# A graph layer on one core: vector pairs multiplied in turned form, vector matrices in two row halves, row statistics on ScalarE

### What is the reference?

```python
out0 = (einsum('eu,ev,uvw->ew', x0, y0, w000) + INV_SQRT3 * einsum('euk,evk,uvw->ew', x1, y1, w110)) / sqrt(fan0)
out1 = (einsum('eu,evk,uvw->ewk', x0, y1, w011) + einsum('euk,ev,uvw->ewk', x1, y0, w101)) / sqrt(fan1)
# x0, x1 of h; y0, y1 of a; 64 scalars, 32 vectors
return x + h + merge(out0 + x0 @ lu0 / sqrt(64), out1 + einsum('euk,uv->evk', x1, lu1) / sqrt(32))
```

### What was edited?

- The three components' pair products of vectors (`w110`) are formed in turned form, pairs on partitions, by GpSimd from a broadcast load `h1b` of the turned `h` and a repeated, transposed `a`; they are not added over the components, but each is a chunk sum of its own (24 instead of 8, with no transpose).
- T101 and T011 are made together, each from 64 rows of the TensorE array (weights and operands in partitions 0 to 63 and 64 to 127), one half of the output rows at a time, in two PSUM banks.
- All products of vectors are added over the two kinds by GpSimd; VectorE reduces them one block later; results are stored one block later.
- In the first stage ScalarE makes the row statistics instead of VectorE, one conversion is dropped, placing the windows comes after list 1, normalizing and table blocks begin earlier, and turned vectors are stored to DRAM as well.
- In the second stage products run two groups ahead instead of three, and a bounds check of a loaded index is dropped.

```diff
@@ -56,7 +56,7 @@
     NJ = -(-NG // P)
     NSLOT = 8
     NPART = 2
-    AHEAD = 3
...
@@ -75,13 +75,19 @@
     HC = 16
     VA = M0 - 2 * HC
     VF = 16
-    NTC = NC - HC
+    NTC = C0 - HC
+
+    UL = P // M1
+    QC = 3 * C1
+    NSUM = HC + QC + NTC
+    HM = M1 // 2
     NQ = NTC // TQ
     assert 2 * M0 == P and NQ * TQ == NTC and VA % (2 * TQ) == 0 and VF % (2 * TQ) == 0
 
     table = nc.dram_tensor("table", (N, TW), f32, kind="Internal").ap()
     h_dram = nc.dram_tensor("h_dram", (N, D), f32, kind="Internal").ap()
     h0t_dram = nc.dram_tensor("h0t_dram", (NB, M0, B), f32, kind="Internal").ap()
...
@@ -196,9 +201,7 @@
         mask_ps = pconst[:, MASK0:MASK0 + T * NCOMBO]
         psS = early.enter_context(nc.psum_tensor("list_sums", [P, 2, 512], f32))
 
-        FIRST_RELU = 3
-
-        LATE = 3
+        FIRST_RELU = 1
 
         def relus_after(i):
             return [b for b in range(NB) if FIRST_RELU + b // 2 == i]
@@ -207,7 +210,7 @@
 
         def turned_after(i):
 
-            return [b for b in range(NB - LATE) if 4 + b * (NL - 4) // (NB - LATE) == i]
+            return [b for b in range(NB) if 2 + b * (NL - 2) // NB == i]
 
         def added_after(i):
 
...
@@ -275,6 +278,8 @@
                     slot = b % 2
                     sp.wait_ge(s["hT_copied"], 2 * b + 2)
                     sp.dma_start(h0t_dram[b, :, :], hT[:, slot, :]).then_inc(h0T_stored[slot], 16)
+                    for k in range(3):
+                        sp.dma_start(h1t_dram[b, :, k, :], h1T[k * M1:(k + 1) * M1, slot, :]).then_inc(h0T_stored[slot], 16)
                     sp.wait_ge(s["tab_copied"], b + 1)
...
@@ -392,12 +398,28 @@
                                 (U1[:, V:2 * V], 1 / np.sqrt(FAN_M)), (U1[:, 2 * V:], 1 / np.sqrt(M1))):
                     act.activation(part, part, ACT.Copy, scale=float(c)).then_inc(s["U_scaled"], 1)
 
+
+                act.wait_ge(s["nodes_loaded"], 32)
+                for b in range(NB):
+                    act.activation(h_sb[:, b, :], hx_sb[:, b, :], ACT.Copy, accum_out=sums_x[:, 0, b:b + 1]
+                                   ).then_inc(s["means_ready"], 1)
+                act.wait_ge(s["means_ready"], NB)
+                act.activation(nrm[:, 0, :], sums_x[:, 0, :], ACT.Copy, scale=-1.0 / D).then_inc(s["means_ready"], 1)
+                act.wait_ge(s["means_ready"], NB + 1)
+                for b in range(NB):
+                    act.activation(h_sb[:, b, :], hx_sb[:, b, :], ACT.Square, bias=nrm[:, 0, b:b + 1],
+                                   accum_out=sums_x[:, 1, b:b + 1]).then_inc(s["squares_ready"], 1)
+                act.wait_ge(s["squares_ready"], NB)
+                act.wait_ge(s["consts_made"], 18)
+                act.activation(nrm[:, 1, :], sums_x[:, 1, :], ACT.Sqrt, bias=eps[:, 0:1], scale=1.0 / D
+                               ).then_inc(s["std_ready"], 1)
+
                 def copy_turned(b):
...
@@ -658,33 +670,17 @@
                                           s16[:, cn].unsqueeze(2).broadcast_to([PP, T, NCOMBO]), ALU.is_equal
                                           ).then_inc(s["combos_marked"], 1)
 
...
-                        ins.then_inc(s["v"], 1)
-                    dve.wait_ge(s["v"], n[0])
-                    dve.tensor_scalar(nrm[:, 0, :], mv[:, :, 1], 1e-5, None, ALU.add).then_inc(s["var_ready"], 1)
-
                 def norms():
                     dve.wait_ge(s["std_ready"], 1)
                     link(dve.reciprocal(nrm[:, 2, :], nrm[:, 1, :]))
-                    dve.scalar_tensor_tensor(nrm[:, 3, :], mv[:, :, 0], -1.0, nrm[:, 2, :], ALU.mult, ALU.mult
-                                             ).then_inc(s["norm_ready"], 1)
+                    dve.tensor_tensor(nrm[:, 3, :], nrm[:, 0, :], nrm[:, 2, :], ALU.mult).then_inc(s["norm_ready"], 1)
                 rank_lists(BOUNDS[0], BOUNDS[1])
                 dve.wait_ge(s["rec_made"], 2)
-                place_windows()
                 for i in range(NL):
                     build_list(i)
                     if i == 1:
-                        statistics()
-                    if i == 2:
+                        place_windows()
+                    if i == 0:
                         norms()
                     for c in range(1, len(BOUNDS) - 1):
                         if i == (BOUNDS[c] - 2) // 2 * 2 - 1:
...
                              wu000[2 * HC:M0].rearrange("u v w -> (u v) w").rearrange("(c p) w -> p c w", p=P)
                              ).then_inc(wl, 16)
-                sp.dma_start(W0[:, C0:NC, :], wu110.rearrange("u v w -> (u v) w").rearrange("(c p) w -> p c w", p=P)
-                             ).then_inc(wl, 16)
-                sp.dma_start(W101_in[:, :, :], wu101.rearrange("u v w -> v u w")).then_inc(wl, 16)
...
+                sp.dma_start(W1_in[0:M0, :, :], wu101.rearrange("u v w -> v u w")).then_inc(wl, 16)
+                sp.dma_start(W1_in[M0:P, :, :], wu011).then_inc(wl, 16)
...
+                        sp.dma_start(h1b[i * M1:(i + 1) * M1, f * C1 // 2:(f + 1) * C1 // 2, :, :].rearrange("p c k n -> p (c k n)")[:, None, :],
+                                     h1t_dram[0:1, i * C1 + f * C1 // 2:i * C1 + (f + 1) * C1 // 2].rearrange(
+                                         "b c k n -> b (c k n)")[None, :, :].broadcast_to([M1, 1, C1 // 2 * 3 * B])
+                                     ).then_inc(h1b_in[f], 16)
                 for b in range(2):
                     for r0, r1 in SPLITS:
...
@@ -962,6 +978,9 @@
 
                     act.activation(Gs[:, slot, :], G_nodes[0:B, bass.ds(b, 1), :].rearrange("p b f -> p (b f)"),
                                    ACT.Copy).then_inc(u["block_staged"], 1)
+                    act.activation(a1s[:, slot, :, :].rearrange("p k (i v) -> p k i v", v=M1),
+                                   G_nodes[0:B, bass.ds(b, 1), M0:D].rearrange("p b (k v) -> p (b k) v", v=M1)
+                                   .unsqueeze(2).broadcast_to([B, 3, UL, M1]), ACT.Copy).then_inc(u["block_staged"], 1)
 
                 def prepare(b, slot, part):
 
...
@@ -971,6 +990,10 @@
                         act.activation(dst, of, ACT.Copy).then_inc(u["prepared"], 1)
                     if part == 0:
                         copy(vT[:, slot, :], psA[0:M1, 1, 0:B])
+
+                        if not isinstance(b, int) or b > 1:
+                            act.wait_ge(u["pairs_by_pool"], 2 * b - 2)
+                        copy(a1r[:, slot, :, :].rearrange("p k n -> p (k n)"), psA[:, 1, P:P + 3 * B])
                     elif part == 1:
                         copy(a_sb[:, slot, :], psA[0:B, 0, 0:D])
                         copy(a00[:, slot, :, :], psA[0:B, 0, None, 0:M0].broadcast_to([B, 2, M0]))
...
@@ -1030,37 +1053,36 @@
                 def prepare(b, slot, part):
 
...
+                        pe.transpose(psA[0:M1, 1, 0:B], Gs[:, slot, D:GW], idn)
+                        for k in range(3):
+                            last = pe.transpose(psA[:, 1, P + k * B:P + (k + 1) * B], a1s[:, slot, k, :], idn)
                     elif part == 1:
                         pe.wait_ge(u["prepared"], NPREP * b + 2)
                         pe.matmul(psA[0:B, 0, 0:D], idn, Gs[:, slot, 0:D], start=True, stop=False)
...
-
-                    if not isinstance(b, int) or b > 0:
-                        pe.wait_ge(u["T_used"], 2 * b)
-                    pe.wait_ge(u["prepared"], NPREP * b + 5)
-                    for i in range(2):
-                        last = pe.matmul(psT[0:B, i, :], a0T[0:M0, slot, :],
-                                         W101[:, i * 16:(i + 1) * 16, :].rearrange("p w u -> p (w u)"),
-                                         start=True, stop=True)
-                    last.then_inc(u["T_ready"], 1)
-
-                def second_products(b, slot):
-
-                    pe.wait_ge(u["T_used"], 2 * b + 1)
+                def products(b, slot, i):
+
+
+                    if not isinstance(b, int) or b > 0 or i > 0:
+                        pe.wait_ge(u["T_used"], 4 * b + 2 * i)
+                    pe.wait_ge(u["prepared"], NPREP * b + 6)
                     pe.wait_ge(h0T_in[slot], (b - slot) * 8 + 16)
-                    for i in range(2):
-                        last = pe.matmul(psT[0:B, i, :], h0T_u[:, slot, :],
-                                         W011[:, i * 16:(i + 1) * 16, :].rearrange("p w v -> p (w v)"),
-                                         start=True, stop=True)
+                    outs = HM * M1 // 2
+                    for part in range(2):
+                        cols = slice(part * outs, (part + 1) * outs)
+                        for kind in (1, 0):
+                            rows = slice(0, M0) if kind else slice(M0, P)
+                            of = a0T if kind else h0T_u
+                            last = pe.matmul(psT[0:B, kind, cols], of[rows, slot, :],
+                                             W1[rows, i * HM + part * HM // 2:i * HM + (part + 1) * HM // 2, :]
```

(188 more changed lines are left out.)

95 lines of the change are left out of this document (39 added, 56 removed).

### Where does the old version spend its time?

The page is one execution under the profiler, slowest core; times in us unless marked ns, Lnnn a source line. Parts: engine busy times, 40 slices in busy tenths (PEclk is TensorE's granted clock), DMA queues, the critical chain, the costliest instruction groups (busy, mean ns, idle before and its releaser), DMA issues. The chain is left out here.

```text
span 1170.2 us, 24177 instructions
## 1 busy us (share of the span) xinstructions
PE 1006.7 (86%) x7538; PEld 859.1 (73%) x7538; DVE 956.9 (82%) x1672; ACT 711.1 (61%) x1939; POOL 895.0 (76%) x754
## 2 busy tenths in 40 slices
PE   0269989387989898997989898898999999999998
PEld 0269978287989898997988888895666666666665
DVE  8999872276887787777878787876999999999997
ACT  1015422455766566675866666536888888888883
POOL 2048867476777777777777777757999999999996
PEclk9979989599999999999999999996999999999998
DMA  6001151698666666666666666653333333333330
GB/s 158 0 6 49 53 149 52 107 256 231 179 179 178 181 178 181 180 179 182 178 181 179 179 181 179 182 140 75 82 83 86 84 83 83 83 83 83 83 83 9
DMA packets 96176, 148.51 MB, mean 127 GB/s; under 512 B 54281, under 2 KB 71876, under 8 KB 96092
## 3 DMA queue, kind: packets, MB, share of 16 engines
q0 software_dynamic: 29440, 100.86, 31.3%
q1 hardware_dynamic: 66652, 46.62, 18.3%
HBM read 134.42 MB, written 13.01 MB: 126 GB/s over the span
## 5 line engine op out<-in xcount | busy, mean ns | idle before, releaser
L835 PE MATMUL G_part<-Z,O 128*125 128x192 f32 x1736 | 458.7, 346 | 82.8 <-DVE G L868 59.5
L779 POOL DMA_INDIRECT Z<-table,idx x434 | 425.1, 979 | 137.0 <-issue 114.2
L835 PEld LDWEIGHTS G_part<-Z,O 128*125 128x125 f32 x1736 | 264.0, 192 | 90.8 <-ACT O L809 54.5
L836 PE MATMUL G_part<-Z,O 128*125 128x96 f32 x1736 | 313.1, 263 | 0.0
L836 PEld LDWEIGHTS G_part<-Z,O 128*125 128x125 f32 x1736 | 311.1, 192 | 0.0
L806 ACT ACTIVATE O<-node_numbers,rec_all 128x250 f32<-128x250 f32 x434 | 194.5, 495 | 187.5 <-PE G_part L836 187.5
L983 ACT ACTIVATE pairs<-agg,hs 125x64 f32<-125x64 f32 x784 | 201.7, 337 | 0.0
L809 ACT ACTIVATE O<-O,one 128x500 f32<-128x500 f32 x217 | 154.5, 712 | 7.1
L850 DVE TENSOR_TENSOR rv<-Z,rec_all 128x192 f32<-128x192 f32 x217 | 77.1, 355 | 99.3 <-issue 62.8
L1148 POOL TENSOR_TENSOR q<-hs,agg 125x1024 f32<-125x1024 f32 x75 | 142.4, 1927 | 15.9 <-ACT agg L971 13.8
L856 DVE SCALAR_TENSOR_TENSOR Z<-Z,rec_all 128x160 f32<-128x160 f32 x434 | 146.0, 376 | 0.0
(11 more groups left out here) (166 smaller groups left out, 1356.1 us busy)
## 6 DMA issues: line engine op xcount, KB each, us to landing
hb<-h0t_dram SPq DMA_DIRECT2D x50, 500.0 KB, 6.0
Z<-table,idx POOLq DMA_INDIRECT x434, 3.5
table<-tab SPq DMA_DIRECT2D x25, 154.0 KB
hx_sb<-in_x SPq DMA_DIRECT2D x1, 1750.0 KB
h_dram<-h_sb SPq DMA_DIRECT2D x1, 1750.0 KB
hs<-h_dram SPq DMA_DIRECT2D x25, 70.0 KB
out<-res SPq DMA_DIRECT2D x25, 70.0 KB
rec_dram<-zeros SPq DMA_DIRECT2D x1, 1302.0 KB, 7.2
```

The lines of the kernel that those rows point to most:

```text
L779: pool.indirect_dma_start(Z[:, slot, j, 0:TW], None, table, bass.IndirectOffsetOnAxis(ap=idx[:, t:t + 1], axis=0)).then_inc(gathered[slot] ...
L835: pe.matmul(to, of, Z[:, slot, j, 0:GW], start=j == 0, stop=False)
L836: last = pe.matmul(to[:, M0:D], of, Z[:, slot, j, TW:ZW], start=False, stop=j == GT - 1)
```

### How long did it take before?

| | |
|---|---|
| time, median of 3 | 1168.41 us (1167.29 to 1170.97) |
| profiled execution: time, span | 1172.23 us, 1170.2 us |
| busy, share of the span: PE, DVE, ACT, POOL | 86%, 82%, 61%, 76% |
| mean granted TensorE clock | 0.959 |
| DMA moved | 148.51 MB, mean 127 GB/s |
| last indirect gather issued | 780.36 us |

### What was expected?

The prediction took three stages in a row as the bound, with GpSimd pacing the last at 14.2 to 14.3 us a block. 1168.4 - 10 (first stage) - 4 (blocks) + 2 (end) = about 1156 us, range 1138 to 1179.

### Faster or slower?

Slower: a run takes 0.8% more time than it did.

The changed kernel took 1178.49 us (median of 5, 1176.89 to 1179.91) against 1168.41 us: ratio 1.008, 95% interval 1.0057 to 1.0103. It is slower by about 10 us. The profiled executions have spans of 1177.2 and 1170.2 us.

A forecast was written before the change was run, and what follows sets the result against it.

The forecast's parts named there:

- GpSimd sets the pace at 14.2 to 14.3 us: Last stage, per block: GpSimd's products, additions and result bound the block, giving 2 to 5 us less over 25 blocks.
- Size of the turned products: Last stage, GpSimd: two products of 1,500 elements, both operands read in full at 2.3 ns an element, 3.4 us each.
- TensorE: Last stage: about 1.4 us more work, 2 us back from overlapping the two kinds of T, near 13.5 us a block.
- the strongest way named to a slower kernel: Last stage: row halves do not overlap, TensorE needs 15.4 us a block, 25 us more, 1183 us; slower had chance 0.16.
- the first stage: VectorE loses 9.3 us of conversion, statistics and merging to ScalarE; lists begin 10 us earlier; 10 us taken as gain.
- the tail of table blocks: End of the first stage: TensorE work starts earlier, so the last three blocks' tail shrinks; no size of its own.
- the end: Last block of the last stage: it ends with an addition and a whole reduction in series, 2 us more.
- The two other ways: Last stage: row halves not overlapping, 1183 us; or products at 1.87 ns an element, a block of 13.6 us, 1138 us.
- the main sum: Whole kernel: 1168.4 - 10 (first stage) - 4 (last stage's blocks) + 2 (last block's end) = about 1156 us.

### Why was the prediction wrong?

The forecast was 1156 us, faster; the change made the kernel 0.8% slower, 1178.49 against 1168.41 us.

- **The main cause.** The turned pair products need a broadcast load of 1.5 MB a block, and the forecast had no term for it. SyncE issues all transfers of the update in order and waits for each block's store to land before it issues the next loads. Before the change the store was issued when nearly all loads had landed, and its wait was 1.0 us. Now it follows right behind 2.5 MB of broadcasts and its wait is 5.4 us, and a load of 78 KB that ScalarE needs lands 6.8 to 6.9 us after it starts. A block took 15.1 us, where GpSimd has 13.6 us of work. With the store's landing awaited one block later and the scalar columns of that load issued ahead of the broadcasts, with the same bytes and the same work on the engines, the kernel took 1146.48 us, 2.15% less than the kernel before, which took 1171.22 us on the chip of these runs. With half of the new broadcast bytes left out and nothing else changed it took 1149.85 us.
- **The step that failed: "GpSimd sets the pace at 14.2 to 14.3 us".** GpSimd was 89% busy in the update and waited for VectorE, VectorE for ScalarE, ScalarE for the load. The forecast summed the block for GpSimd, VectorE and TensorE and left out SyncE's queue, which before the change had 2 issues of broadcasts a block and afterwards 10 (7 and 15 issues in all). Its 9 us of issues and 5.4 us of waiting make 14.4 of the 15.1 us.
- **Neither wait alone was the cause.** With the store's landing awaited later and nothing else, the kernel took 1171.47 us; with the scalar columns loaded early and nothing else, 1195.08 us, because two issues more lengthen a queue that already sets the pace (the mean block went from 15.1 to 15.9 us). Only both together gave 1146.48 us.
- **A reading of the late load that fell.** Before the runs I had put it down to VectorE's second half of the products, which frees the buffer of `h`. SyncE never waited for it: the product ended at about 941.2 us, while SyncE was busy with earlier issues until 941.6 and came to the load at 942.08. The load's place in the line delayed it, in issues and in bytes.
- **Size of the turned products.** They were put at 3.4 us each and took 3.12, 2.08 ns an element; the rate read from rows of additions was too high by a tenth. With 3.12 the sum for GpSimd is 2 x 3.12 + 2 x 3.45 + 0.43 = 13.6 us, and with both waits removed the block was 13.9.
- **Right: TensorE.** It was put at 13.5 us a block and was busy 13.2 (175.50/200 of 15.1). The two kinds of T overlap in their row halves; the strongest way named to a slower kernel, that they would not, did not happen. The kernel became slower by another way.
- **Right in size, not in its cause: the first stage.** About 10 us were expected, mostly from taking 9.3 us of statistics and conversion from VectorE, and the first gather came 9.9 us earlier (211.53 against 221.45). VectorE's first list did begin 9.9 us earlier, but the last record scatter was issued only 3.0 us earlier. Before, the last table blocks came after it, the last copy of one at 213.02; now the last such copy, at 200.67, is done before it. So some 3 us came from the lists and the other 7 from the tail of table blocks, which the forecast named without a size. The rows, before and then after:

```profile
46.22 2.28 DVE L638 TENSOR_TENSOR work<-psum_consts,winh 121x2048 f32<-121x2048 f32 x1
204.98 0.96 POOL L368 DMA_INDIRECT rec_dram<-stage,dest  x1 [0.30 <-issue]
213.02 0.60 ACT L411 ACTIVATE tab<-psTab 125x512 f32<-125x512 f32 x1 [2.61 <-PE psTab L496]
```

```profile
36.37 2.29 DVE L650 TENSOR_TENSOR work<-psum_consts,winh 121x2048 f32<-121x2048 f32 x1
201.96 0.96 POOL L374 DMA_INDIRECT rec_dram<-stage,dest  x1 [0.30 <-issue]
200.67 0.60 ACT L433 ACTIVATE tab<-psTab 125x512 f32<-125x512 f32 x1 [1.36 <-PE psTab L512]
```

- **Right: the end.** 2 us were expected for the last block's addition and reduction in series. From the end of VectorE's last product to the end of the span it is 9.9 us, and 8.2 before.
- **Luck, and a slip.** The measured time lies inside the stated range of 1138 to 1179 us, but by chance: nothing in the range stood for SyncE's queue. The two other ways, 1183 and 1138 us, leave out the 2 us for the end that the main sum has, and the first lies outside the range.

### What carries over to other kernels?

Count the queue that issues transfers as an engine: its issues, and above all its waits for its own transfers to land, whose length depends on the bytes ahead of them. A store whose landing is awaited right after its issue cost 1.0 us a block here while little was ahead of it, and 5.4 us, and with that the pace, once a change had added loads in front of it; wait for it one step later, and issue small loads that an engine needs soon ahead of large ones. When a change takes work off every engine and none of them is busy any more, look at what the transfer queue waits for. A second wait can stand right behind the first: here removing one gave 0.7%, removing the other alone cost 1.2%, and both together gave 3%.

### What was not expected of the hardware?

Four pairs of TensorE passes on the two row halves ran side by side, from the timeline of the changed kernel:

```profile
936.66 0.48 PE L1083 MATMUL psT<-W,a0T 64*125 64x256 f32 x1
936.66 0.48 PE L1083 MATMUL psT<-W,h0T_u 64*125 64x256 f32 x1
936.97 0.38 PE L1083 MATMUL psT<-W,a0T 64*125 64x256 f32 x1
936.98 0.38 PE L1083 MATMUL psT<-W,h0T_u 64*125 64x256 f32 x1
...
937.40 0.38 PE L1083 MATMUL psT<-W,a0T 64*125 64x256 f32 x1
937.41 0.38 PE L1083 MATMUL psT<-W,h0T_u 64*125 64x256 f32 x1
```

Eight passes take 1.1 us (936.66 to 937.79), so a block's two kinds of T, sixteen such passes, cost 2.2 us instead of 3.9 (twice 1.97, one after the other). The Trainium skill (TensorEngine Tiling (Array Packing), Gotcha 1: PSUM Pressure) says that different row tiles write to different PSUM banks; the kernel lays the two kinds out so, and the rows agree that they then overlap.

GpSimd's product of two operands read in full took 3118 ns for 1,500 elements, 2.08 ns each, while its addition in place takes 3453 ns for 1,536, 2.25 ns each. What makes the difference was not tried.
